# Mamba2 mixer, six local-attention layers and a last norm on eight cores: both norms with tokens on partitions, layer 0 in fp32, weight loads and value copies in another order

### What is the reference?

```python
# per core: x is (1, 256, 128)
x = x + layernorm(mixer(layernorm(x)))       # the mixer
y = layernorm(x)
for i in range(6):                           # the layers
    y = attention(shift_tokens(y), Wqkv[i], q_scale[i], k_scale[i], Wo[i]) + y
    y = ffn(shift_tokens(y), ...) + y
return x + layernorm(y)                      # the last norm

def mixer(x):                                # Mamba2, 2 heads of 128, state 64
    z, xBC, dt_raw = split(x @ W_in.T)       # 256, 384 and 2 columns
    xBC = silu(conv4(xBC) + conv_b)          # causal depthwise convolution, 4 taps
    xs, B, C = split(xBC)                    # 256, 64, 64
    dt = softplus(dt_raw + dt_bias); A = -exp(A_log)
    # state-space scan; in closed form y[q] = sum over k <= q of
    #   (C[q].B[k]) * exp(cs[q] - cs[k]) * dt[k] * xs[k],  cs = cumsum(dt * A)
    return ((y + xs * D_skip) * silu(z)) @ W_out.T

def attention(x, ...):                       # 16 heads of 64, windows of 32 tokens
    q, k, v = split(x @ Wqkv)                # q and k normalised per head, scaled, rotated
    return local_attention(q, k, v) @ Wo     # each window sees itself and the one before
```

### Which lines change?

Mixer: x stays with tokens on partitions (xt). Its three norms take mean and variance by bn_stats and bn_aggr of VectorE, one pass for each tile of 128 tokens, with Ln and Exp on one number a token; the normalised tile is then transposed on TensorE. The second tile of x comes through ScalarE's queue. The convolution of channels 0 to 127 joins that of B and C on TensorE (four diagonal matmuls), and channels 128 to 255 stay on VectorE; the diagonals and tri_r are made by GpSimd. C moves to the lower partitions by a matmul and a copy instead of a transfer. The output projection puts tokens on partitions. Softplus has three steps fewer. TensorE gets bf16 matmuls of 512 columns on zeros in five places (keep_busy). The transfers of layer 0's weights and of layer 1's q and k weights are issued with no wait; the other weights of layer 1 are issued in the layers block.

Layers: q and k of layer 0 are one fp32 matmul each on the weights as loaded, so nothing of layer 0 is split; the first two q and k pieces of layer 2 are issued behind unit 1's projection; each value copy is issued ahead of the weight piece that it stood behind.

Last norm: two 64-row matmuls with the identity bring each tile to PSUM with tokens on partitions, bn_stats, bn_aggr, Ln and Exp follow, then one scaling and one addition, and the store.

The new lines of the mixer's transfers:

```diff
+        sync.dma_start(xt[:, 0, :], x[0, 0:P, :]).then_inc(x_in[0], 16)
+        sync.dma_start(win[:, D_INNER:PROJ], w_in_t[:, D_INNER:PROJ]).then_inc(win_dma, 16)
+            sync.dma_start(heads[:, n, :], row.partition_broadcast(P)).then_inc(heads_dma, 16)
+        sync.dma_start(tri[:, :], consts[:, P:4 * P]).then_inc(tri_dma, 16)
+        sync.dma_start(win[:, 0:D_INNER], w_in_t[:, 0:D_INNER]).then_inc(z_dma, 16)
+        sync.dma_start(rope_in[:, :], rope).then_inc(scale_dma, 16)
+            sync.dma_start(scales_in[:, n, :].rearrange("p (l d) -> p l d", l=DEPTH), row.partition_broadcast(P)).then_inc(scale_dma, 16)
+        sync.dma_start(wout[:, :, :], w_out_t.rearrange("(h p) d -> p h d", p=P)).then_inc(wout_dma, 16)
+        for k in range(4):
+            load_raw(sync, wts, loaded, w_qk, 0, k)
+        for half in range(2):
+            load_v(sync, wts, loaded, w_v, 0, half)
+        for half in range(2):
+            load_o(sync, wts, loaded, w_o, 0, half)
+        for half in range(2):
+            load_w1(sync, wts, loaded, w_1, 0, half)
+        load_w2(sync, wts, loaded, w_2, 0)
+        for k in range(4):
+            load_raw(sync, wts, loaded, w_qk, 1, k)
```

The core of the mixer's new compute lines (GpSimd, TensorE, ScalarE, VectorE in this order):

```diff
...
+        nc.gpsimd.memset(raw[:, :, 0:3], 0.0).then_inc(setup, 1)
+        pool.wait_ge(ident_dma, 16)
+        pool.wait_ge(conv_dma, 16)
+        for n, c in enumerate((2, 0)):
+            for k in range(D_CONV):
+                ins = nc.gpsimd.tensor_scalar(diag[:, n, k, :], ident[:, :], convw[:, c, k:k + 1], None, ALU.mult)
+            ins.then_inc(diag_done, 1)
+        pool.wait_ge(tri_dma, 16)
+        nc.gpsimd.tensor_copy(tri_r[:, 0:P], tri[:, 0:P])
+        nc.gpsimd.tensor_copy(tri_r[:, P:2 * P], tri[:, 0:P])
+        nc.gpsimd.tensor_copy(tri_r[:, 2 * P:3 * P], tri[:, P:2 * P]).then_inc(tri_done, 1)
+        pool.wait_ge(setup, 5)
+        nc.gpsimd.tensor_tensor(wts["centre"][:, :], ident[:, :], ones_mean[:, :], ALU.subtract)
+        def keep_busy(dst, count):
+            for _ in range(count):
+                nc.tensor.matmul(dst[:, 0:512], zeros_b[:, 0:P], zeros_b[:, :], start=True, stop=True, skip_group_check=True)
...
+        pe.wait_ge(setup, 1)
+        keep_busy(bank[7], 10)
...
+        for t in range(TILES):
+            pe.wait_ge(norm_done[0], t + 1)
+            nc.tensor.transpose(bank[0][:, tile(t)], xn[:, t, :], ident[:, :]).then_inc(xnT_mm, 1)
+        keep_busy(bank[7], 2)
+        pe.wait_ge(win_dma, 16)
+        pe.wait_ge(xnT_evac, 1)
...
+        project(4, bank[1][:, 0:TOK]).then_inc(proj_mm[4], 1)
+        project(3, bank[3][:, 0:TOK]).then_inc(proj_mm[3], 1)
+        project(2, bank[2][:, 0:TOK]).then_inc(proj_mm[2], 1)
+        pe.wait_ge(z_dma, 16)
+        pe.wait_ge(setup, 5)
+        project(0, bank[5][:, 0:TOK])
+        project(1, bank[5][:, TOK:2 * TOK]).then_inc(proj_mm[0], 1)
+        convolve(0, 4, bank[4][:, 0:SEQ])
+        convolve(1, 2, bank[1][:, 0:SEQ])
...
+        pe.wait_ge(silu_done[2], 1)
+        nc.tensor.matmul(bank[4][0:D_STATE, 0:SEQ], ident[:, D_STATE:P], cv[:, 2, :], start=True, stop=True).then_inc(c_mm, 1)
+        pe.wait_ge(silu_done[0], 1)
+        for t in range(TILES):
+            nc.tensor.transpose(bank[2][:, tile(t)], cv[:, 0, tile(t)], ident[:, :])
+        pe.wait_ge(silu_done[1], 1)
+        for t in range(TILES):
+            mm = nc.tensor.transpose(bank[2][:, tile(2 + t)], cv[:, 1, tile(t)], ident[:, :])
+        mm.then_inc(xnat_mm, 1)
+        pe.wait_ge(c_moved, 1)
+        pe.wait_ge(proj_evac[3], 1)
+        nc.tensor.matmul(bank[3][:, 0:2 * P], cv[0:D_STATE, 2, 0:P], c_low[:, :], start=True, stop=True)
+        nc.tensor.matmul(bank[3][:, 2 * P:3 * P], cv[0:D_STATE, 2, P:2 * P], c_low[:, P:2 * P],
+                         start=True, stop=True).then_inc(g_mm, 1)
+        keep_busy(bank[5], 4)
+        pe.wait_ge(xnat_evac, 1)
+        for h in range(NHEADS):
...
+        mm.then_inc(y_mm, 1)
+        keep_busy(bank[4], 6)
+        pe.wait_ge(y_steps, NHEADS + 1)
+        pe.wait_ge(wout_dma, 16)
+        pe.wait_ge(sp_step, CS_STEPS)
+        for t in range(TILES):
...
+                mm = nc.tensor.matmul(out_bank[t][:, 0:DIM], yy[:, h, tile(t)], wout[:, h, :], start=(h == 0),
...
+        keep_busy(bank[4], 10)
+        for t in range(TILES):
+            pe.wait_ge(norm_done[2], t + 1)
+            nc.tensor.transpose(xs_bank[t][:, 0:P], xn[:, t, :], ident[:, :]).then_inc(xsT_mm, 1)
+        act.dma_start(xt[:, 1, :], x[0, P:2 * P, :]).then_inc(x_in[1], 16)
+        act.dma_start(convw[:, :, :], conv_cols).then_inc(conv_dma, 16)
...
+        def root(s, t, count):
+            act.wait_ge(stats[s], 2 * (t + count))
+            r = rstd[:, s, t:t + count]
+            nc.scalar.activation(r, mv[:, s, t:t + count, 1], ACT.Ln, bias=eps_col[:, 0:1]).then_inc(rooted[s], 1)
+            act.wait_ge(rooted[s], 2 * t // count + 1)
+            nc.scalar.activation(r, r, ACT.Exp, scale=-0.5).then_inc(rooted[s], 1)
+        root(0, 0, TILES)
+        act.wait_ge(heads_dma, 48)
+        nc.scalar.activation(heads[:, 3, :], heads[:, 0, :], ACT.Exp).then_inc(sp_act, 1)
+        act.wait_ge(xnT_mm, TILES)
+        nc.scalar.copy(xnT[:, :], bank[0][:, 0:TOK]).then_inc(xnT_evac, 1)
+        act.wait_ge(setup, 5)
+        act.wait_ge(proj_mm[4], 1)
+        nc.scalar.copy(raw[:, 2, 3:], bank[1][:, 0:TOK]).then_inc(proj_evac[4], 1)
+        act.wait_ge(proj_mm[3], 1)
+        nc.scalar.copy(raw[:, 1, 3:], bank[3][:, 0:TOK]).then_inc(proj_evac[3], 1)
+        act.wait_ge(sp_step, 2)
+        nc.scalar.activation(sp[:, E, :], sp[:, NEG, :], ACT.Exp).then_inc(sp_act, 1)
+        act.wait_ge(proj_mm[2], 1)
+        nc.scalar.copy(raw[:, 0, 3:], bank[2][:, 0:TOK]).then_inc(proj_evac[2], 1)
+        act.wait_ge(sp_act, 2)
+        nc.scalar.activation(sp[:, L, :], sp[:, E, :], ACT.Ln, bias=1.0).then_inc(sp_act, 1)
+        load_table(nc, act, SILU_SET)
+        act.wait_ge(proj_mm[0], 1)
+        nc.scalar.activation(zs[:, :, :], bank[5][:, :].rearrange("p (c s) -> p c s", c=2), ACT.Silu).then_inc(proj_evac[0], 1)
+        act.wait_ge(conv_mm[0], 1)
+        nc.scalar.activation(cv[:, 2, :], bank[4][:, 0:SEQ], ACT.Silu, bias=convw[:, 2, D_CONV:D_CONV + 1]).then_inc(silu_done[2], 1)
+        act.wait_ge(conv_mm[1], 1)
+        nc.scalar.activation(cv[:, 0, :], bank[1][:, 0:SEQ], ACT.Silu, bias=convw[:, 0, D_CONV:D_CONV + 1]).then_inc(silu_done[0], 1)
+        act.wait_ge(tap, D_CONV)
+        nc.scalar.activation(cv[:, 1, :], cv[:, 1, :], ACT.Silu).then_inc(silu_done[1], 1)
...
+        act.wait_ge(c_mm, 1)
+        nc.scalar.copy(c_low[:, :], bank[4][0:D_STATE, 0:SEQ]).then_inc(c_moved, 1)
+        for h in range(NHEADS):
+            act.wait_ge(diff_done, h + 1)
+            nc.scalar.activation(dec[:, h, :], dec[:, h, :], ACT.Exp).then_inc(dec_done, 1)
+        act.wait_ge(xnat_mm, 1)
+        nc.scalar.copy(xnat[:, :, :], bank[2][:, :].rearrange("p (k d) -> p k d", k=4)).then_inc(xnat_evac, 1)
+        for t in range(TILES):
+            root(1, t, 1)
+        for t in range(TILES):
+            root(2, t, 1)
+        for t in range(TILES):
+            act.wait_ge(xsT_mm, t + 1)
+            nc.scalar.copy(xs[DH:P, 0, t * P + 1:t * P + 1 + P], xs_bank[t][DH:P, 0:P])
...
+        def statistics(s, t, src):
+            nc.vector.bn_stats(st6[:, s, t, :], src).then_inc(stats[s], 1)
+            dve.wait_ge(stats[s], 2 * t + 1)
+            nc.vector.bn_aggr(mv[:, s, t, :], st6[:, s, t, :]).then_inc(stats[s], 1)
+        def scale(s, t, src):
+            return nc.vector.tensor_scalar(xn[:, t, :], src, mv[:, s, t, 0:1], rstd[:, s, t:t + 1], ALU.subtract, ALU.mult)
+        for t in range(TILES):
+            dve.wait_ge(x_in[t], 16)
+            statistics(0, t, xt[:, t, :])
+        dve.wait_ge(rooted[0], 2)
+        for t in range(TILES):
+            scale(0, t, xt[:, t, :]).then_inc(norm_done[0], 1)
...
+        step(nc.vector.tensor_tensor(sp[:, L, :], sp[:, L, :], sp[:, ET, :], ALU.mult))
+        dve.wait_ge(conv_dma, 16)
+        dve.wait_ge(proj_evac[3], 1)
+        dve.wait_ge(setup, 5)
+        for k in range(D_CONV):
+            if k == 0:
+                ins = nc.vector.tensor_scalar(cv[:, 1, :], raw[:, 1, 0:SEQ], convw[:, 1, 0:1],
+                                              convw[:, 1, D_CONV:D_CONV + 1], ALU.mult, ALU.add)
+            else:
+                dve.wait_ge(tap, k)
+                ins = nc.vector.scalar_tensor_tensor(out=cv[:, 1, :], in0=raw[:, 1, k:k + SEQ], scalar=convw[:, 1, k:k + 1],
+                                                     in1=cv[:, 1, :], op0=ALU.mult, op1=ALU.add)
+            ins.then_inc(tap, 1)
...
+        for h in range(NHEADS):
+            dve.wait_ge(row_mm, h + 1)
+            for lo, hi, c in key_blocks(h):
+                ins = nc.vector.tensor_scalar(dec[:, h, lo:hi], row_bank[h][:, lo:hi], sp[:, CS, c:c + 1], 0.0,
+                                              ALU.subtract, ALU.min)
```

(207 more changed lines are left out.)

506 lines of the change are left out of this document (61 added, 445 removed).

### What did one profiled run look like?

The page is one execution under the profiler, slowest core; times in us unless marked ns, Lnnn a source line. Parts: engine busy times, 40 slices in busy tenths (PEclk is TensorE's granted clock), DMA queues, the critical chain, the costliest instruction groups (busy, mean ns, idle before and its releaser), DMA issues. The chain is left out here.

```text
span 298.6 us, 10645 instructions; the slowest of 8 cores (296.9 to 298.6 us)
## 1 busy us (share of the span) xinstructions
PE 255.0 (85%) x4348; PEld 188.8 (63%) x4348; DVE 194.7 (65%) x386; ACT 195.6 (65%) x405; POOL 148.2 (50%) x156
## 2 busy tenths in 40 slices
PE   2775537999999999899999999999999999997654
PEld 1553214476786776677767678676886677865553
DVE  0288537468595794775958868588586794875123
ACT  2352244466978859578697786886968859577253
POOL 0000726947659366575593754937649274380000
PEclk9995555799999999999999999999999999999955
DMA  5339902011422415414234242340510502003000
GB/s 116 101 84 280 330 24 65 20 45 39 110 72 80 118 40 133 122 37 126 72 97 127 71 127 72 72 112 8 134 63 22 127 3 56 5 2 74 2 0 18
DMA packets 14495, 23.94 MB, mean 80 GB/s; under 512 B 2736, under 2 KB 6512, under 8 KB 14448
## 3 DMA queue, kind: packets, MB, share of 16 engines
q1 hardware_dynamic: 14448, 23.27, 29.4%
HBM read 17.47 MB, written 0.13 MB: 59 GB/s over the span
## 5 line engine op out<-in xcount | busy, mean ns | idle before, releaser
L973 POOL TENSOR_TENSOR qk<-qk 128x512 f32<-128x512 f32 x48 | 61.5, 1281 | 39.1 <-DVE qk L1411 39.1
L1411 DVE TENSOR_TENSOR qk<-psum,tab 128x1024 f32<-128x1024 f32 x48 | 58.5, 1219 | 9.6 <-ACT sqr L1257 9.2
L986 POOL TENSOR_TENSOR qk<-qk,rn 128x512 f32<-128x512 f32 x48 | 49.0, 1043 | 9.0 <-ACT rn L1268 7.5
L966 POOL TENSOR_TENSOR wl<-wraw,wh 128x512 fp32r<-128x512 f32 x20 | 25.6, 1278 | 24.5 <-ACT wh L1242 24.5
L149 ACT ACT_TABLE_LOAD x27 | 34.6, 1283 | 2.3 <-PEq L104 1.2
L1257 ACT ACTIVATE sqr<-psum 128x512 f32<-128x512 f32 x48 | 28.4, 592 | 8.1 <-PE psum L1020 8.1
L1418 DVE TENSOR_REDUCE ss<-sqr 128x8 f32<-128x512 f32 x48 | 31.4, 674 | 0.0
L1314 ACT COPY oT<-psum 128x512 f32<-128x512 f32 x24 | 14.0, 586 | 22.1 <-PE psum L1043 21.5
L1043 PE MATMUL psum<-ident,qk 128*128 128x128 f32 x192 | 27.4, 283 | 0.3 <-POOL qk L986 0.3
L1032 PE MATMUL psum<-wv,xs 128*64 128x512 f32 x96 | 26.9, 637 | 0.8 <-DVE qk L1411 0.8
L1018 PE MATMUL psum<-wh,xh 128*128 128x512 f32 x48 | 22.9, 478 | 4.9 <-DVE xl L1399 4.1
(11 more groups left out here) (168 smaller groups left out, 527.3 us busy)
## 6 DMA issues: line engine op xcount, KB each, us to landing
wraw<-in_w_qk SPq DMA_DIRECT2D x24, 256.0 KB, 3.9
v_even<-v_odd SPq DMA_DIRECT2D x36, 130.0 KB, 2.4
wv<-in_w_v SPq DMA_DIRECT2D x12, 256.0 KB, 3.5
wo<-in_w_o SPq DMA_DIRECT2D x12, 256.0 KB, 3.0
w<-in_w SPq DMA_DIRECT2D x12, 170.5 KB, 3.2
w<-in_w SPq DMA_DIRECT2D x6, 192.0 KB, 3.9
v_even<-v_odd SPq DMA_DIRECT2D x12, 65.0 KB, 2.1
win<-in_w_in_t SPq DMA_DIRECT2D x1, 321.0 KB, 4.3
```

Of the source, the lines that this page charges most:

```text
L966: nc.gpsimd.tensor_tensor(wl[:, layer % 2, qk_columns(k)], wraw[:, layer % 2, qk_columns(k)], wh[:, layer % 2, qk_columns(k)].bitcast(F32) ...
L973: nc.gpsimd.tensor_tensor(c, c, s[:, :, ::-1, :], ALU.add).then_inc(rope_added[k], 1)
L986: nc.gpsimd.tensor_tensor(h, h, w, ALU.mult).then_inc(qk_done[k], 1)
L1411: nc.vector.tensor_tensor(qk[:, k, :, :].rearrange("p w (h d) -> p w h d", d=DH), src, table, ALU.mult).then_inc(roped[k], 1)
```

### How long did it take before?

| | us |
|---|---|
| median of 3 runs | 316.0 |
| lowest, highest | 302.02, 323.92 |
| profiled execution, its own time | 300.49 |
| its span on the slowest core | 298.6 |
| spans of the eight cores | 296.9 to 298.6 |

### What happened to the run time?

The edit saved 4.1% of the run time.

| | before | after |
|---|---|---|
| median, lowest and highest us | 309.01, 301.66 to 323.92 (4 runs) | 289.27, 287.75 to 289.94 (4 runs) |
| profiled execution, its own time | 300.49 | 287.75 |
| span of the slowest core | 298.6 (core 2) | 285.7 (core 7) |
| spans of the eight cores | 296.9 to 298.6 | 280.5 to 285.7 |
| mean granted clock by core | 0.920 to 0.930 | 0.956 to 0.974 |

The ratio is 0.9587, 95% interval 0.9559 to 0.9615: the kernel became 4.1% faster. The median of before contains disturbed runs, so the ratio, not the difference of the medians, says what the change did.

A forecast was written before the change was run, and what follows sets the result against it. It took both ends as chains of small dependent steps and the middle as bound by TensorE. Gains of 11 + 1.5 + 1.5 + 0 + 2.8, about 17 us, gave 284 from 300.5, raised to 288 for higher measured times; range 279 to 304.

The forecast's parts named there:

- the sum behind it: Whole kernel: 11 + 1.5 + 1.5 + 0 + 2.8, about 17 us off the profiled 300.5, so 284.
- The mixer's front: Mixer, first norm to scan's product: first projections about 4 us earlier, the scan's product at 21 us instead of 24.66.
- What I expected from the product to the state: Mixer, scan's product at 21 us to xs at about 31: two norms at 2 us each, product and gate shorter.
- the split's term: Layer 0, xs to first projection: without the input's split about 1.5 of 2.25 us goes.
- the clock's: Layer 0: clock held at 1.00 instead of 0.50 wins 2 to 4 us, one chance in two; 1.5 expected.
- The zero matmuls: TensorE's clock in layer 0: zeros may hold it at 1.00, winning 2 to 4 us, one chance in two.
- The middle: Middle, TensorE busy 19.28 of 20 us: new order of value copies and weight pieces worth nothing or half a microsecond.
- The feared loss of granted clock in the middle: Middle, over 200 us: ten hundredths of clock lost take back 20 us and more, time 312; chance of slower 0.02.
- The last norm: End of kernel, 291.05 to 296.70: 2.8 us instead of 5.65, so 2.8 us won.

### Why was the prediction right, and where its terms were off?

The forecast was faster by over 2%, 288 us, range 279 to 304. Measured were 289.27 us and a ratio of 0.9587. Direction and range held. The nearness of 288 and 289.27 is partly luck: the sum behind it was 17 us off 300.5, that is 284, and 4 us were added because measured times of before lay higher. The gain was 12.7 us on the profiled executions (300.49 to 287.75), so the sum asked for some 4 us too much: the mixer gave 8.3 us for 11, layer 0 2.2 for 3, the last norm 2.3 for 2.8.

**The main cause.** The start of the program became shorter: the first q and k projection of layer 0 started at 34.4 us instead of 44.6, 10.2 of the 12.9 us by which the profiled span shrank. Two things make it, and each is worth less without the other. First, the mixer with tokens on partitions. Its largest part lies between the end of the gate and the finished state: 7.0 us (27.11 to 34.10) for 13.1 (29.26 to 42.37). A norm no longer waits for two matmuls of 128x256 in fp32 (1.22 us each at half clock) with full-width square, Ln and Exp between them, but for Ln and Exp on one number a token (0.29 and 0.20 us). Of these 6.1 us, 0.9 is the split's price: without the split the old form took 12.2. The other 5 are the form of the norm: at half clock throughout, on a core of the kernel without zero matmuls, the new form took 7.1 us. Full clock alone would have won a part of them, for on the one core where it stood at full speed for most of this stretch, the old form took 9.9. Another 2.2 us of the mixer's gain lie ahead of the end of the gate. Second, layer 0 without a split of weights and input: with the new mixer and last norm but the old layers block, and so with the split back, the kernel took 293.36 us, ratio 0.9755; with the whole change 0.9587. So new mixer and last norm are worth about 7.4 us beside the split, and the layers block the other 5, of which about 3 are the split's work in the mixer, 1.9 the start of the first projection and 0.3 the unit behind it.

**The mixer's front: mis-sized.** I put the first projections 4 us earlier and the scan's product at 21 us; they came 2.0 us earlier and at 23.22. I had not seen that ScalarE's copy of the transposed norm stands in order behind an Exp that waits for three small transfers until 8.28 us. TensorE idles 2.6 us behind that wait, its clock stood at half from then until about 15 us, and the ten passes of the projections took 4.61 us; on a core whose transfers landed 1.3 us sooner it kept full clock, and they took 2.40. With copy and Exp exchanged the first matmul started at 5.9 to 6.8 us, 4.3 earlier than before on the core with 6.58, and the state was ready at 30.5 on the median core (29.0 to 33.2); I had put it at 31. What I expected from the product to the state, 10 us, nearly held: 10.9. In it the two norms took 5.2 us together (28.91 to 34.10), for the 4 that I gave them.

**Layer 0: the split's term held, the clock's did not.** I put 3 us, 1.5 for the start without a split and 1.5 for the clock. Measured: 1.94 from state to first projection and 0.30 from there to unit 1. The clock did rise earlier, at about 42 us instead of 56, and gave almost nothing: with more zeros it stood at full speed all through layer 0's first unit on some cores, and the unit took 17.6 us there, as it does with a fall that begins under the first projections, and 17.9 in the kernel before at half clock almost throughout. The unit is not deaf to the clock: with half clock over the first projections it took 18.2 to 18.3 us, and with a fall late in it 19.7 to 19.8. What I left out is the split's price in the mixer. Where GpSimd's subtraction ran beside VectorE work on operands in SBUF, one of the two took 1.6 to 3.2 times as long: an addition 1.33 us for 0.42, the scan's weights 2.83 for 1.41, four casts 3.57 for 1.43, or the subtraction itself 2.04 for 1.27.

The Trainium skill, GPSIMD Engine Reference, Specifications, has GpSimd's SBUF interfaces shared with VectorE, with contention for VectorE instructions in a 2-port perf mode or with two SBUF inputs. The traces agree on the second: beside the same subtractions, a product with one operand in PSUM kept its 0.42 us, and the addition with both in SBUF took 1.33 (0.42 where GpSimd had nothing to do). The casts have one SBUF input and took 3.57 us for 1.43; that they ran in a 2-port perf mode no run here shows.

**The zero matmuls: worth nothing that the time shows.** Without them the ratio is 0.9595 (0.9548 to 0.9642). I gave them one chance in two of 2 to 4 us. The ten at the start end at 5.4 us and the next two at 6.3, and behind them TensorE idles until 8.9 for the late copy; on the slowest core the projections then run at half clock with or without them. The later ones carry the clock over the last norms to about 35 us on the slowest cores, and then it falls in layer 0's first unit, where a fall at that point costs nothing: 17.6 us, as at full clock. Whether they are worth something once the copy comes early was not tried.

**The middle: right.** TensorE was busy 19.3 of 20 us before and after, and from unit 1's first projection to the last block it was 228.47 and 228.37 us. With the value copies put back behind the weight pieces the kernel took 288.99 us, ratio 0.9597, so their order is worth nothing that this measurement shows (interval 0.9547 to 0.9646). The feared loss of granted clock in the middle did not come: 1.00 from 70 to 260 us on all eight cores.

**The last norm: right but for half a microsecond.** The chain from its first piece to its last took 3.3 us (280.44 to 283.76) for 5.65; I had put 2.8. Store and all, 2.3 us were won for 2.8 forecast.

**What eats gains made at the front.** Two versions show that microseconds won ahead of layer 0 do not reach the time one for one. With the copy of the transposed norm ahead of the waiting Exp the state was ready 2.8 us earlier on the median core of the profiled execution; over four executions the median core ended 1.2 us earlier, the slowest 0.3, and the ratio was 0.9579, which the measurement cannot tell from 0.9587. With layer 0 in fp32 alone six of eight cores ended at 294.1 to 296.6 us (before: 296.9 to 298.6), but two had their clock fall a second time at 58 us and ended at 300.7 and 300.5, and the ratio was 1.0019. In both profiled executions the slowest core was one whose clock fell late in layer 0's first unit, and that unit took 19.8 us there for 18.3 on cores without the late fall. Why one core falls and another with almost the same busy time does not is left open.

### What carries over to other kernels?

For a norm on the path between two stages, statistics with tokens on partitions cost a chain of steps on one number a token; two matmuls with a matrix of 1/n cost their full width twice, and nearly twice again at half clock (1.22 us each for 0.70). Look also for work on the path that stands in an engine's order behind a wait that does not concern it: here it cost the wait itself and then TensorE's clock for the next 6 us. Before preparing data on GpSimd beside VectorE, count what its instructions with two SBUF operands will lose, since the preparation may cost more there than what it saves later. Read gains on eight cores from all eight: the median core says what the edit did, the slowest what the metric will show. And read them over several executions: the profiled one alone put the early copy's gain on the median core at 2.7 us, four put it at 1.2.
